# A two-layer decoder kernel: experts tile by tile at both ends of layer C, two experts' first layer in three F32R products

## The chip, the cores and the metric

The kernel runs on the 8 cores of one Trainium2 chip. Each core takes 4 of the 32 sequences of the batch and computes the whole network for them; the cores exchange nothing. A core has TensorE (matrix products, from SBUF into PSUM), VectorE, ScalarE and GpSimd for everything else, and SyncE, which here only starts DMAs. The metric is the device time of the slowest core in microseconds, as the median of several runs. Two dies hold four cores each (0 to 3 and 4 to 7).

## The reference

The input x is (32, 64, 128), with a context of the same shape. Six sublayers follow one another, each with a residual sum and a layer normalisation. The letters are those of the kernel.

```python
x = _layernorm(x + _L0_attn_ref(x, ...))          # A: linear attention, elu + 1 features
x = _layernorm(x + _L0_xattn_ref(x, ctx, ctx, ...))  # B: cross attention, causal mask
x = _layernorm(x + _L0_ffn_ref(x, ...))           # C: experts
x = _layernorm(x + _L1_attn_ref(x, ...))          # D: self-attention with rope
x = _layernorm(x + _L1_xattn_ref(ctx, x, ...))    # E: cross attention, relative bias
x = _layernorm(x + _L1_ffn_ref(x, ...))           # F: one expert of 8, gelu
```

C and F in full:

```python
weights = softmax(x @ gate_w + gate_b)            # C: 4 routed experts, top 2
shared = (relu(x @ sw1 + sb1) @ sw2 + sb2).sum(over 2 shared experts) / 2
routed = sum over the top 2 of weight * (relu(x @ rw1[e] + rb1[e]) @ rw2[e] + rb2[e])
probs = softmax(xf @ Wr.T)                        # F: router over 8
y = (gelu(xf @ W1[7] + b1[7]) @ W2[7] + b2[7]) * probs[:, 7:8]
```

Each expert has a hidden width of 512 over 128 features. All 6 experts of C are computed for all tokens.

## The kernel before

A core's 256 tokens are two tiles of 128 (t = 0, 1), tokens on the partitions after a normalisation and features on the partitions after a transposition. Five programs, one for each engine, are written out by hand; each engine runs its instructions in the order in which they stand there, and waits on semaphores that others count up. So the order of the text is the order of the work, and an instruction that waits holds up all behind it on its engine.

SyncE and, for one piece, ScalarE start all input DMAs at the beginning, in the order of need: xT, the row of biases (behind a memset of GpSimd), pack A (the weights of A's query product, the block mask, the identity), context, pack B, x, the key mask, two experts, pack C, five experts, the second-layer biases and the table of the relative bias.

An attention layer (`attention_body`, once for each engine) goes: scores into four PSUM banks, `maximum` and `shift` on VectorE, `exponentiate` on ScalarE, `turn_probs` (transposition) on TensorE, copies out by ScalarE and VectorE, `attend`, `divide_heads` on VectorE, `turn_heads`, `take_headsT` on ScalarE, `project_out`. Then `collect` and `variance` on VectorE, the root either by logarithm and exponent on ScalarE (`deviation`, the pairs of `BY_LOG`) or by a power on GpSimd (`BY_POWER`), `normalize` on VectorE, `turn_x` on TensorE, `take_xT` on ScalarE. `keep_busy` are products with zeros that nobody reads.

C runs over 24 blocks, four for each of 6 experts. `hidden(f, j)` is a block's first layer for both tiles at once (256 columns) into one of three PSUM banks, `activate` on ScalarE takes it out, `output(f, j, t)` is its second layer for one tile. `hidden_half` is the first layer for one tile; with it the first four blocks are done, first for tile 0 (`first_tile`), then for tile 1, so that tile 0 needs no normalised tile 1. The others follow for both tiles, the first layer three blocks ahead of the second. The gate of C is a product per tile; ten small steps on VectorE (`gate_step`) make weights of it, and between the second and the third ScalarE takes an exponent (`take_gate`). VectorE adds each expert's output to y_C (`add_sum_C`), and the last expert's sums are followed by the normalisation.

Into layer D, `open_rotated` puts the biases of q, k and of their turned twins into PSUM, `project_rotated` adds the products, `rope_products` and `rope_sum` on VectorE make the rotated q and k, and ScalarE and GpSimd mask the keys by head (`mask_keys`, `mask_turned_keys`). GpSimd also adds the key mask to the relative bias for E (`add_key_mask`, two large operations, when the table has landed), in the midst of C.

F has one expert, 4 blocks, tile 0 first. Its router is a product of the normalised x per tile, `router_shift` on VectorE, an exponent on GpSimd (`exponentiate_gate`), `router_weight` on VectorE. The output of the last normalisation leaves by two DMAs.

## Time and profile before

| | |
|---|---|
| median of 3 runs | 90.22 us (89.84 to 90.22) |
| the profiled execution's own time | 90.18 us |
| its span, slowest core (core 2) | 88.0 us |
| spans of the cores | 87.2 to 88.0 us |
| TensorE busy | 79.5 us, 90% of the span |
| VectorE, ScalarE, GpSimd busy | 52.9, 47.8, 23.7 us |
| mean granted TensorE clock, by core | 0.990 to 1.000 |
| input DMAs | the last one lands at 28.6 us on core 2 |

The span runs from a core's first to its last instruction; the time also holds what lies around it, 2.2 us here. "Busy" of TensorE holds pipelined products and is no measure of how near it is to its peak. An instruction row gives its start and its length in microseconds, and in brackets how long the engine had been idle ahead of it and who ended that. A group of rows is only shown where the prediction uses it, further down.

### The profile page before, as it was taken

The page shows a single profiled execution, that of the slowest core. Times are in us where ns is not written, and L with a number is a line of the kernel's source. Part 1 is how long each engine was busy: PE and PEld are TensorE (multiplying, and loading weights), DVE is VectorE, ACT ScalarE, POOL GpSimd, SP SyncE. Part 2 cuts the span into 40 slices and gives each one's busy share as a digit, 9 for nine tenths or more (in the row PEclk, how much of TensorE's full clock was granted, in tenths as well). Part 3 has the DMA queues.
Part 4 walks back from the last instruction along what each step waited for, and adds up shares of the span by engine and source line. Part 5 has one row for each costly group of instructions (what it writes and reads, how often), then busy time and mean ns, then how long its engine had stood idle before and what let it go on. Part 6 is the DMA issues. An engine that isn't in the chain of part 4 may idle for free.

```text
span 88.0 us, 1860 instructions; the slowest of 8 cores (87.2 to 88.0 us)
## 1 busy us (share of the span) xinstructions
PE 79.5 (90%) x692; PEld 58.8 (67%) x692; DVE 52.9 (60%) x162; ACT 47.8 (54%) x122; POOL 23.7 (27%) x32
## 2 busy tenths in 40 slices
PE   6999996999989999999999998999989899999900
PEld 2595463347959899999999985347852278778700
DVE  0205899798734049952102758697765998742870
ACT  4115076479345655646464226969754488554850
POOL 7401156000002695000000025995000000227810
PEclk9999999999999999999999999999999999999999
DMA  1789899999995000000000000000000000000002
GB/s 13 129 220 257 229 281 272 300 346 331 255 134 205 2 0 0 4 0 0 7 0 0 0 0 0 0 0 7 0 0 0 0 0 7 0 0 0 0 0 60
DMA packets 3049, 6.73 MB, mean 77 GB/s; under 512 B 353, under 2 KB 1633, under 8 KB 3042
## 3 DMA queue, kind: packets, MB, share of 16 engines
q1 hardware_dynamic: 2754, 6.44, 27.4%
q10 hardware_dynamic: 288, 0.20, 0.7%
q8 instruction: 5, 0.08, 0.4%
q14 instruction: 2, 0.02, 0.0%
HBM read 6.50 MB, written 0.13 MB: 75 GB/s over the span
## 4 chain that ended last, share of the span: by engine, by line
PE 76%; DVE 11%; ACT 5%; issue 2%; POOL 2%; ACTq 0%; POOLq 0%
PE ps_s L559 10%; PE ps_m L459 7%; PE ps_s L575 6%; PE ps_s L418 5%; PE ps_s L305 4%; PE ps_t L432 4%; PE ps_m L575 4%; PE ps_s L550 3%; PE ps_t L575 3%; DVE row_max L987 3%; PE ps_m L470 3%; PE ps_m L305 2%; POOL g_exp L1206 2%; DVE heads L931 2%; DVE shifted L1001 2%
## 5 line engine op out<-in xcount | busy, mean ns | idle before, releaser
L792 ACT ACTIVATE shifted<-ps_s,pc 128x256 f32<-128x256 f32 (+1 forms) x36 | 14.5, 426 | 11.4 <-PE ps_s L559 7.6
L1189 POOL TENSOR_TENSOR rstd<-var_eps,minus_half 128x1 f32<-128x1 f32 x7 | 4.1, 584 | 48.5 <-DVE var_eps L944 48.5
L559 PE MATMUL ps_s<-xT,w_ff 128*128 128x256 f32 x40 | 11.9, 380 | 0.0
L987 DVE TENSOR_REDUCE row_max<-ps_s 128x16 f32<-128x1024 f32 x6 | 7.3, 1220 | 1.8 <-PE ps_s L418 1.7
L575 PE MATMUL ps_s<-w_ff,shifted 128*128 128x128 f32 x48 | 8.0, 280 | 0.0
L1001 DVE TENSOR_TENSOR shifted<-ps_s,row_max 128x512 f32<-128x512 f32 x12 | 7.7, 685 | 0.2
L575 PEld LDWEIGHTS ps_s<-w_ff,shifted 128*128 128x128 f32 x48 | 7.4, 191 | 0.6
L753 ACT ACTIVATE probs<-shifted 128x512 f32<-128x512 f32 x9 | 5.5, 631 | 2.4 <-DVE shifted L1001 2.3
L559 PEld LDWEIGHTS ps_s<-xT,w_ff 128*128 128x128 f32 x40 | 6.1, 192 | 0.0
L432 PE MATMUL ps_t<-pa,probs 128*128 128x128 f32 x36 | 5.7, 281 | 0.2
L432 PEld LDWEIGHTS ps_t<-pa,probs 128*128 128x128 f32 x36 | 4.0, 140 | 2.3 <-ACT probs L753 1.9
L550 PE MATMUL ps_s<-xT,w_ff 128*128 128x128 f32 x32 | 5.4, 291 | 0.1
L418 PE MATMUL ps_s<-k_heads_B,qT 64*64 64x512 f32 x32 | 4.8, 610 | 0.7 <-ACT qT L737 0.4
L1240 POOL TENSOR_TENSOR rel_keys<-rel,key_neg 128x1024 f32<-128x1024 f32 x2 | 4.7, 2358 | 1.7 <-DMA rel<-in_rel_table 1.7
L575 PEld LDWEIGHTS ps_m<-w_ff,shifted 128*128 128x128 f32 x32 | 4.8, 191 | 0.4
L575 PE MATMUL ps_m<-w_ff,shifted 128*128 128x128 f32 x32 | 4.9, 274 | 0.0
L305 PE MATMUL ps_s<-nothing 128*128 128x512 bf16 x10 | 4.0, 554 | 0.9 <-POOL nothing L1244 0.9
L550 PEld LDWEIGHTS ps_s<-xT,w_ff 128*128 128x128 f32 x32 | 4.2, 191 | 0.6 <-ACT shifted L792 0.4
L575 PE MATMUL ps_t<-w_ff,shifted 128*128 128x128 f32 x32 | 4.5, 280 | 0.1
L575 PEld LDWEIGHTS ps_t<-w_ff,shifted 128*128 128x128 f32 x32 | 4.1, 191 | 0.3 <-ACT shifted L792 0.3
L1094 DVE SCALAR_TENSOR_TENSOR y_C<-ps_m,g_weights,y_C 128x128 f32<-128x128 f32 x4 | 1.2, 347 | 4.5 <-PE ps_m L575 4.5
L772 ACT COPY probsT<-ps_t 128x512 f32<-128x512 f32 x6 | 3.5, 587 | 0.7 <-PE ps_t L432 0.4
(185 smaller groups left out, 165.3 us busy)
## 6 DMA issues: line engine op xcount, KB each, us to landing
w_ff<-in_w_experts SPq DMA_DIRECT2D x7, 512.0 KB, 12.9
pc<-in_pack_c SPq DMA_DIRECT2D x1, 605.0 KB, 10.8
rel<-in_rel_table SPq DMA_DIRECT2D x2, 256.0 KB, 17.1
b<-in_b_rows SPq DMA_DIRECT2D x1, 448.0 KB, 17.3
pb<-in_pack_b SPq DMA_DIRECT2D x1, 289.5 KB, 5.4
pa<-in_pack_a SPq DMA_DIRECT2D x1, 204.5 KB, 4.9
pb<-in_pack_b SPq DMA_DIRECT2D x1, 128.5 KB, 4.8
xT<-in_xT SPq DMA_DIRECT2D x1, 128.0 KB, 3.0
```

Of the source, the lines that this page charges most:

```text
L305: pe.matmul(bank_[:], nothing[:].broadcast_to([P, P]), nothing[:].broadcast_to([P, 512]), start=True, stop=True)
L418: mm = pe.matmul(ps_s[t][half][batch(b), :], q[rows_, batch(b)], k_heads[lay.name][rows_, t * BT + b, :, :], start=False, stop=True, skip_ ...
L432: mm = pe.transpose(ps_t[half][:, i * P:(i + 1) * P], probs[:, t, first:first + 2, :], ident)
L459: mm = pe.matmul(ps_m[t][batch(b), i * 2 * HV:(i + 1) * 2 * HV], probsT[:, t, i, batch(b)], v_heads[lay.name][:, t * BT + b, i, :], start= ...
L550: pe.matmul(h_bank[j % 3][:, tok(t)], w1(expert(f, 0), j), xT[:, 1 + 3 * f, tok(t)], start=True, stop=True).then_inc(s_mm1, 1)
L559: pe.matmul(h_bank[j % 3][:, 0:N], w1(e, j % FB), xT[:, 1 + 3 * f, :], start=True, stop=True)\
L575: pe.matmul(acc_bank[group][t][:, t * D:(t + 1) * D], h[:, (f * C_BLOCKS + j) % RING, tok(t)], w2(e, j % FB), start=first and t == 0 and g ...
L753: act.activation(probs[:, t, some, :], shifted[:, t, some, :], ACT.Exp, scale=HD**-0.5 if lay is not LAYER_E else 1.0).then_inc(s_exp, 1)
L792: act.activation(h[:, k % RING, some], h_bank[j % 3][:, some], ACT.Relu if f == 0 else ACT.Gelu, bias=W("C_b1" if f == 0 else "F_b1")[:, j ...
L987: dve.tensor_reduce(row_max[:, t, :], ps_s_tile[t][:].rearrange("p (h k) -> p h k", k=S), AX.X, ALU.max)\
L1001: dve.tensor_tensor(shifted[:, t, some, :], ps_s[t][half][:].rearrange("p (h k) -> p h k", k=S), row_max[:, t, some].unsqueeze(2).broadcas ...
L1240: pool.tensor_tensor(rel_keys[:, t, :, :], rel[:], key_neg[:, t, :].unsqueeze(1).broadcast_to([P, H, S]), ALU.add)\
```

## The change

- **Start.** The first 129 columns of pack A's second part (query weights and their bias) come by a DMA of their own, started before the row of biases; the rest follows where all of it stood.
- **Attention.** The `keep_busy` products in the attention bodies are gone, except those in the scores of E. In B, VectorE normalises tile 0 ahead of dividing the heads of tile 1, ScalarE copies its transposition ahead of the heads, and TensorE starts C's blocks of tile 0 ahead of B's last `project_out`.
- **C.** The first 8 blocks (APART, the shared experts) run tile by tile, and so do the last 4 (from TOGETHER on); the 12 between run for both tiles.
- **F32R.** For the second and third routed expert, VectorE splits the first-layer weights (`split_weight`) and the normalised x (`split_input`) into a rounded high part and a low part in F32R, and `hidden` makes three F32R products of them (high x high, low x high, high x low) in place of one F32 product.
- **Into D.** One of the four bias products is gone: VectorE adds that bias in `rope_products(0, 0)`, in two instructions. The others stand between transpositions and projections, and the rope steps come in another order.
- **Last router.** For tile 1 the logits come from the sum before its normalisation: `centre_gate` (in D) takes the mean out of the router's weights, `turned_sum` makes the transposed sum, `gate_raw` the logits, and `router_shift` scales by 1/deviation.

On VectorE, between the last normalisation of B (x_new, tile 1) and the gate of C (g_max), nothing stands before:

```order
-L936 BN_STATS stats<-ps_m 128x6
-L940 BN_AGGR mean_var<-stats 128x2
-L944 TENSOR_SCALAR var_eps<-mean_var 128x1
-L951 TENSOR_SCALAR x_new<-ps_m,mean_var,rstd 128x128
-L1044 TENSOR_REDUCE g_max<-ps_m 128x2
-L1045 TENSOR_TENSOR g_shifted<-ps_m,g_max 128x2x4
```

and now, in the same place, the splits of two experts' weights (w_ff) stand ahead of the gate and those of x behind it:

```order
+L1053 TENSOR_SCALAR x_new<-ps_m,mean_var,rstd 128x128
+L1217 CAST w_hi<-w_ff 128x512
+L1219 TENSOR_TENSOR w_lo<-w_ff,w_hi 128x512
+L1217 CAST w_hi<-w_ff 128x512
+L1219 TENSOR_TENSOR w_lo<-w_ff,w_hi 128x512
+L1165 TENSOR_REDUCE g_max<-ps_m 128x2
+L1166 TENSOR_TENSOR g_shifted<-ps_m,g_max 128x2x4
+L1224 CAST x_hi<-xT 128x128
+L1226 TENSOR_TENSOR x_lo<-xT,x_hi 128x128
```

Four whole-width instructions moved in ahead of the two gate steps.

On ScalarE, over C (shifted<-ps_s is the activation of a block, g_exp the gate's exponent, log_var and rstd the deviation of tile 0 for layer D), before:

```order
-L792 ACTIVATE shifted<-ps_s,pc 128x128 x4
-L792 ACTIVATE shifted<-ps_s,pc 128x256
-L832 ACTIVATE g_exp<-g_shifted 128x2x4
-L792 ACTIVATE shifted<-ps_s,pc 128x256 x19
-L726 ACTIVATE log_var<-mean_var,eps 128x1
-L728 ACTIVATE rstd<-log_var 128x1
```

and now:

```order
+L881 ACTIVATE shifted<-ps_s,pc 128x128 x4
+L926 ACTIVATE g_exp<-g_shifted 128x2x4
+L881 ACTIVATE shifted<-ps_s,pc 128x128 x4
+L881 ACTIVATE shifted<-ps_s,pc 128x256 x12
+L881 ACTIVATE shifted<-ps_s,pc 128x128 x4
+L806 ACTIVATE log_var<-mean_var,eps 128x1
+L808 ACTIVATE rstd<-log_var 128x1
+L881 ACTIVATE shifted<-ps_s,pc 128x128 x4
```

The gate's exponent stands amid tile 1's first blocks, and the deviation of tile 0 now stands ahead of tile 1's last four activations.

On TensorE, at the end of C (ps_t<-w_ff,shifted are the last expert's outputs, ps_t<-pa,x_new a transposition, the L400 rows the bias products), before:

```order
-L559 MATMUL ps_s<-xT,w_ff 128x256
-L575 MATMUL ps_t<-w_ff,shifted 128x128 x8
-L400 MATMUL ps_m<-row 128x128 x2
-L400 MATMUL ps_s<-row 128x128 x2
-L400 MATMUL ps_m<-row 128x128 x2
-L362 MATMUL ps_t<-pa,x_new 128x128
```

and now:

```order
+L597 MATMUL ps_s<-xT,w_ff 128x128
+L631 MATMUL ps_t<-w_ff,shifted 128x128 x4
+L597 MATMUL ps_s<-xT,w_ff 128x128 x3
+L631 MATMUL ps_t<-w_ff,shifted 128x128
+L597 MATMUL ps_s<-xT,w_ff 128x128
+L631 MATMUL ps_t<-w_ff,shifted 128x128 x3
+L379 MATMUL ps_t<-pa,x_new 128x128
```

All of tile 1's last blocks moved behind tile 0's last output, and no bias product stands between C's end and the first transposition.

The diff, cut to its core:

```diff
         def _(sp):
             sp.dma_start(xT_0[:], xT_in).then_inc(s_xT_in, 16)
+            sp.dma_start(pa[:, FIRST_A:SECOND_A], pack_a[:, FIRST_A:SECOND_A]).then_inc(s_pa_q, 16)
             sp.wait_ge(s_row_zero, 1)
             sp.dma_start(row[0:1, :], rows).then_inc(s_rows, 16)
-            sp.dma_start(pa[:, FIRST_A:], pack_a[:, FIRST_A:]).then_inc(s_pa, 16)
+            sp.dma_start(pa[:, SECOND_A:], pack_a[:, SECOND_A:]).then_inc(s_pa, 16)
...
@@ -498,13 +521,18 @@
                 if following:
                     pe.matmul(ps_s[1][1][:], nothing[:].broadcast_to([P, P]), nothing[:].broadcast_to([P, 512]),
                               start=True, stop=True).then_inc(s_marked, 1)
-                    keep_busy(ps_t[0], 1)
+                    centre_gate()
+                elif lay is LAYER_B:
+                    turn_x(1, 0)
                 else:
-                    keep_busy(ps_t[0], 2 if lay is LAYER_B else 1)
-                if lay is LAYER_E:
                     open_last(0)
                 turn_heads(lay, 1)
                 open_out(lay, 1)
+                if lay is LAYER_B:
+                    first_tile_C()
+                    return
+                if lay is LAYER_E:
+                    open_turned_sum()
                 turn_x(n, 0)
                 project_out(lay, 1)
                 if following:
...
+            def gate_raw():
+
+                pe.wait_ge(s_turned_sum, 1)
+                pe.matmul(logits_F[1], turned_y[:], gate_centred[:], start=True, stop=True).then_inc(s_gate_mm, 1)
...
+            def hidden(j):
+
+                e = expert(0, j)
                 if j % FB == 0:
                     pe.wait_ge(s_w_in[e], 16)
-                pe.wait_ge(s_h, step(f, j - 3))
-                pe.matmul(h_bank[j % 3][:, 0:N], w1(e, j % FB), xT[:, 1 + 3 * f, :], start=True, stop=True)\
+                pe.wait_ge(s_h, step(0, j) - 3)
+                if e in SPLIT:
+                    n, block_ = SPLIT.index(e), slice(j % FB * P, (j % FB + 1) * P)
+                    to = h_bank[(step(0, j) - 1) % 3][:, 0:N]
+                    pe.wait_ge(s_w_lo, n + 1)
+                    pe.wait_ge(s_x_lo, T)
+                    pe.matmul(to, w_hi[:, n, block_], x_hi[:], start=True, stop=False)
+                    pe.matmul(to, w_lo[:, n, block_], x_hi[:], start=False, stop=False)
+                    pe.matmul(to, w_hi[:, n, block_], x_lo[:], start=False, stop=True).then_inc(s_mm1, 1)
+                    return
+                pe.matmul(h_bank[(step(0, j) - 1) % 3][:, 0:N], w1(e, j % FB), xT[:, 1, :], start=True, stop=True)\
                     .then_inc(s_mm1, 1)
...
+            def first_tile_C():
+
+                for j in range(APART):
+                    if j >= LAG:
+                        output(0, j - LAG, 0)
+                    hidden_half(0, j, 0)
+                    if j == 1:
+                        project_out(LAYER_B, 1)
+                    if j == 5:
+                        gate(0, 0)
+                turn_x(1, 1)
+                for j in range(APART - LAG, APART):
+                    output(0, j, 0)
+
...
+            def feed_forward_C():
+
+                for j in range(APART):
+                    if j >= LAG:
+                        output(0, j - LAG, 1)
+                    hidden_half(0, j, 1)
+                    if j == 2:
+                        gate(0, 1)
+                for j in range(APART, TOGETHER):
+                    hidden(j)
+                    for t in range(T):
+                        if t or j - LAG >= APART:
+                            output(0, j - LAG, t)
+                for j in range(TOGETHER, TOGETHER + LAG):
+                    hidden_half(0, j, 0)
                     for t in range(T):
                         output(0, j - LAG, t)
-                for t in range(T):
-                    for j in range(C_BLOCKS - LAG, C_BLOCKS):
-                        output(0, j, t)
+                hidden_half(0, C_BLOCKS - 1, 0)
+                for j in range(TOGETHER, C_BLOCKS):
+                    output(0, j, 0)
+                for j in range(TOGETHER, C_BLOCKS):
+                    hidden_half(0, j, 1)
+                    if j == C_BLOCKS - 2:
+                        output(0, TOGETHER, 1)
+                for j in range(TOGETHER + 1, C_BLOCKS):
+                    output(0, j, 1)
...
-            pe.wait_ge(s_sum_C[T - 1], SHARED_SUM + 3)
-            open_rotated(0, 0)
+            feed_forward_C()
+
+            turn_x(2, 0)
             open_rotated(0, 1)
+            project_rotated(0, 0)
+            project_rotated(0, 1)
             open_rotated(1, 0)
-            turn_x(2, 0)
+            turn_x(2, 1)
             open_rotated(1, 1)
-            project_rotated(0, 0)
-            turn_x(2, 1)
-            project_rotated(0, 1)
             project_rotated(1, 0)
...
+            def feed_forward_C():
+                for j in range(APART):
+                    activate(0, j, t=1)
+                    if j == 3:
                         take_gate()
+                for j in range(APART, TOGETHER):
+                    activate(0, j)
+                for t in range(T):
+                    for j in range(TOGETHER, C_BLOCKS):
+                        activate(0, j, t=t)
+                    if t == 0:
+                        deviation(2, 0)
...
                     maximum(lay, t)
+                    if lay is LAYER_D and t == 0:
+                        rope_sum(1, 1)
                     for half in range(HALVES):
                         shift(lay, t, half)
...
                 variance(n, 0)
-                divide_heads(1, lay)
-                normalize(n, 0, y_sum[0])
+                if lay is LAYER_B:
+                    normalize(n, 0, y_sum[0])
+                    divide_heads(1, lay)
+                else:
+                    divide_heads(1, lay)
+                    normalize(n, 0, y_sum[0])
                 if lay is LAYER_D:
                     seed(1, 0)
                 dve.wait_ge(s_y, lay.tile(1))
                 collect(n, 1, y_sum[1])
                 variance(n, 1)
                 if lay is LAYER_E:
+                    router_maximum(0)
                     router_shift(0)
+                    router_maximum(1)
                 normalize(n, 1, y_sum[1])
+                if lay is LAYER_E:
+                    router_shift(1)
 
...
+                if t:
+
+                    dve.wait_ge(s_rstd_power, BY_POWER.index((4, 1)) + 1)
+                    dve.tensor_scalar(g_shifted[:, t, :], logits_F[t], g_max[:, t:t + 1], rstd[:, t, :], ALU.subtract,
+                                      ALU.mult).then_inc(s_gate, 1)
+                else:
+                    dve.tensor_scalar(g_shifted[:, t, :], logits_F[t], g_max[:, t:t + 1], None, ALU.subtract)\
+                        .then_inc(s_gate, 1)
 
             def router_weight(t):
...
+            def split_weight(e):
+                n = SPLIT.index(e)
+                dve.wait_ge(s_w_in[e], 16)
+                dve.tensor_copy(w_hi[:, n, :], w_ff[:, e, 0:F]).then_inc(s_w_hi, 1)
+                dve.wait_ge(s_w_hi, n + 1)
+                dve.tensor_tensor(w_lo[:, n, :], w_ff[:, e, 0:F], w_hi[:, n, :].bitcast(F32), ALU.subtract)\
+                    .then_inc(s_w_lo, 1)
+
+            def split_input(t):
+                dve.wait_ge(s_xT, normed(1, t))
+                dve.tensor_copy(x_hi[:, tok(t)], xT[:, 1, tok(t)]).then_inc(s_x_hi, 1)
+                dve.wait_ge(s_x_hi, t + 1)
+                dve.tensor_tensor(x_lo[:, tok(t)], xT[:, 1, tok(t)], x_hi[:, tok(t)].bitcast(F32), ALU.subtract)\
+                    .then_inc(s_x_lo, 1)
 
...
                 normalize(2, 0, y_C[:, 0, :])
                 variance(2, 1)
+                rope_products(0, 0)
+                rope_sum(0, 0)
                 normalize(2, 1, y_C[:, 1, :])
...
             attention_body(LAYER_B)
+            for e in SPLIT:
+                split_weight(e)
             for n in range(2):
                 gate_step(n)
+            for t in range(T):
+                split_input(t)
             feed_forward_C()
-            rope_products(0, 0)
-            rope_sum(0, 0)
             rope_products(0, 1)
+            rope_sum(0, 1)
             rope_products(1, 0)
+            rope_sum(1, 0)
             rope_products(1, 1)
-            rope_sum(0, 1)
-            rope_sum(1, 1)
-            rope_sum(1, 0)
```

## Rows read from the trace of the kernel before

**Rows 1.** The page's chain that ended last, share of the span by engine
```profile
PE 76%; DVE 11%; ACT 5%; issue 2%; POOL 2%; ACTq 0%; POOLq 0%
```

**Rows 2.** Stages of core 2: length, then busy us and instructions by engine
```profile
31.00:47.50 16.50, 16.50 (x112) 15.47 (x112) 6.91 (x28) 9.11 (x20) 2.24 (x1) 1.00 0.01 1
```

**Rows 3.** Chain in order of time, core 2: start us, us, what
```profile
20.11 0.21 PE ps_m L305
...
26.40 0.74 PE ps_s L550 x6
...
29.03 0.91 PE ps_s L550 x6
29.95 0.49 PE ps_s L550 x2
...
35.26 0.44 PE ps_s L575 x4
35.70 0.43 PE ps_s L559 x2
...
49.34 0.45 PE ps_m L400 x4
```

**Rows 4.** Instructions in order of time, TensorE's start: start us, us, what
```profile
4.18 0.74 PE L314 MATMUL ps_t<-row 128*128 128x128 f32 x4
...
5.65 0.61 PE L324 MATMUL ps_s<-pa,xT 128*128 128x128 f32 x4
7.11 0.70 PE L328 MATMUL ps_m<-xT,pa 128*128 128x256 f32 x2 [0.85 <-DMA pa<-in_pack_a]
```

**Rows 5.** Instructions in order of time, end of B, tile 0
```profile
24.37 0.20 ACT L728 ACTIVATE rstd<-log_var 128x1 f32<-128x1 f32 x1
...
24.99 0.40 DVE L951 TENSOR_SCALAR x_new<-ps_m,mean_var,rstd 128x128 f32<-128x128 f32 x1
```

**Rows 6.** The page's groups: busy us and mean ns of one, then idle before
```profile
L1001 DVE TENSOR_TENSOR shifted<-ps_s,row_max 128x512 f32<-128x512 f32 x12 | 7.7, 685 | 0.2
```

**Rows 7.** In order of time, GpSimd and VectorE in C: core 0, 1, 2
```profile
29.84 4.66 POOL L1240 TENSOR_TENSOR rel_keys<-rel,key_neg 128x1024 f32<-128x1024 f32 x2 [2.50 <-DMA rel<-in_rel_table]
...
31.69 0.27 DVE L1048 TENSOR_TENSOR g_probs<-g_exp,g_inv 128x8 f32<-128x8 f32 x1
31.99 2.30 DVE L1049 TENSOR_TENSOR g_before<-g_probs 128x32 f32<-128x32 f32 x1
...
27.83 0.41 DVE L951 TENSOR_SCALAR x_new<-ps_m,mean_var,rstd 128x128 f32<-128x128 f32 x1 [0.69 <-POOL rstd L1189]
28.58 4.66 POOL L1240 TENSOR_TENSOR rel_keys<-rel,key_neg 128x1024 f32<-128x1024 f32 x2 [0.78 <-DMA rel<-in_rel_table]
...
32.18 0.16 DVE L1046 TENSOR_REDUCE g_sum<-g_exp 128x2 f32<-128x8 f32 x1 [1.00 <-ACT g_exp L832]
...
32.57 0.69 DVE L1048 TENSOR_TENSOR g_probs<-g_exp,g_inv 128x8 f32<-128x8 f32 x1
```

**Rows 8.** In order of time, ScalarE in C and the end of C
```profile
29.52 1.31 ACT L792 ACTIVATE shifted<-ps_s,pc 128x128 f32<-128x128 f32 x4 [0.59 <-PE ps_s L550]
...
50.03 0.20 ACT L728 ACTIVATE rstd<-log_var 128x1 f32<-128x1 f32 x1
...
50.26 0.35 DVE L951 TENSOR_SCALAR x_new<-y_C,mean_var,rstd 128x128 f32<-128x128 f32 x1
```

**Rows 9.** In order of time, into D: keys masked on ScalarE, scores
```profile
52.88 1.28 ACT L745 ACTIVATE k_heads_D<-qkT,pa 128x128 f32<-128x128 f32 x4 [0.29 <-DVE qkT L982]
...
54.52 1.19 PE L418 MATMUL ps_s<-k_heads_D,qkT 64*64 64x512 f32 x8 [0.28 <-DVE qkT L982]
```

**Rows 10.** In order of time, the router of F and the last sum
```profile
79.31 1.65 POOL L1206 TENSOR_TENSOR g_exp<-base_e,g_shifted 128x8 f32<-128x8 f32 x1
...
81.82 1.65 POOL L1206 TENSOR_TENSOR g_exp<-base_e,g_shifted 128x8 f32<-128x8 f32 x1 [0.85 <-DVE g_sum L1075]
...
84.14 0.35 DVE L1129 SCALAR_TENSOR_TENSOR y_F<-ps_t,g_probs,x_new 128x128 f32<-128x128 f32 x1
```

More of the change, by code:

```diff
@@ L38 @@
 RING = 6
-HALF_BLOCKS = 4
+APART = 2 * F // P
 START_FILL = 7
@@ L852, in _ @@
             attention_body(LAYER_B)
-            feed_forward(0)
-            deviation(2, 0)
+            feed_forward_C()
             take_xT(2, 0)
```

189 lines of the change are left out of this document (112 added, 77 removed).

## The prediction

> **What bounds the kernel now.** I read the share of the chain first, then busy time by stage, then the instructions in order of time at the places that the change touches. TensorE carries 76% of the chain [rows 1], and in the long stretch of layer C it never idles: 16.50 us busy in 16.50 [rows 2]. A block there costs 0.43 us for its first-layer product over both tiles and 0.44 us for its two second-layer products [rows 3], and ScalarE, which takes each block out of PSUM, is busy 9.11 us of the 16.50. Outside that stretch the chain goes through small steps of one tile: a normalisation, a copy, a weight. So the change can gain in three ways: less work on TensorE in C, a wait that ends sooner, a shorter last chain. It can lose where VectorE or ScalarE come to hold up TensorE. The profiled execution took 90.18 us, with a span of 88.0, so 2.2 lie outside the span; the median of the runs is 90.22. I work on core 2, one of the three that end last, in its own times, and add 2.2.
>
> **1. Start.** TensorE's query product waits until 7.11 for the DMA of pack A, though it ended its other work at 5.65 + 4 x 0.11 = 6.10 [rows 4]. The split DMA sends the needed 129 columns ahead of the rest. The product can start at 6.10, and everything behind it follows: up to 1.0 us. But 64 KB now go ahead of the row of biases, for which TensorE waits at 4.18, and VectorE's next steps hang on VectorE itself. Between 0.4 and 0.8; I take -0.65.
>
> **2. End of attention B.** The fills removed stand where TensorE waits anyway for ScalarE's copies; I give them -0.1 in B, -0.1 in E. The x of tile 0 is ready to normalise at 24.37 + 0.20 = 24.57 but waits in VectorE's order until 24.99 [rows 5]. Now it goes first, and the first product of C is behind turn_heads of tile 1 instead of behind project_out, which moves in between. Before, TensorE got through project_out at 26.40 [rows 3]. By the same steps C now starts at 25.93, but still has project_out's 0.22 to do: 0.25 saved. The FFN then runs its tile 0 in 8 blocks without a gap, whereas before the 8 instructions of tile 1's four blocks took 0.91 + 0.49 = 1.40 us instead of 8 x 0.11 = 0.88 [rows 3], and there is more of the kind around the gates: 22.94 us from 26.40 to 49.34, of which 21.9 are work. I take -0.65 more. Halves cost TensorE nothing: 0.11 x 2 x 2 is what a block over both tiles takes.
>
> **3. F32R.** Eight blocks get three products instead of one. The trace has no F32R. An F32 product over 256 columns takes 0.43; a bf16 one over 512 takes 0.21 [rows 3], so one pass over 256 is 0.107. Bounds: three products at a pass each are 0.32 (-0.11 a block, -0.87 in all); three at the F32 price are 1.30 (+6.9 in all). I take the lower, nearest in the number of instructions: the F32 product is two instructions here, these are single. The Trainium skill, "FP8 and Floating Point Precision", section "TensorE Precision Notes", says that reduced-precision FP32 is read and truncated while true FP32 takes four passes; by it the sum would be the -0.87 as well, and no run here shows it yet.
>
> **4. What the split costs VectorE.** Behind the last normalisation of tile 1 VectorE now has four large operations before the gate. A subtraction of 128x512 costs about 0.69 (the shift of that shape [rows 6]); a cast lies between 0.35 (half an element's time) and 0.68 (the same copy into PSUM). With nothing in the way they take 2.1 to 2.7 us and end at about 30.2: TensorE's gate product of tile 1 then ends at about 30.8 (C starts at 25.2, 20 halves of 0.22, two gates of 0.34 and a transposition), so nothing is lost. But something is in the way. GpSimd adds the mask to the relative bias in two operations of 2.33 us each, from 28.58 on core 2 (29.84 on core 0), when the table lands [rows 7]. During these VectorE's additions with two SBUF inputs stand still: of 8 columns, usually 0.17 us, L1048 takes 0.69 on core 2 and ends with GpSimd's second operation; on core 1 L1048 gets through between the two, and the next, L1049, takes 2.30 [rows 7]. So the port changes hands after each instruction: VectorE gets one in, then GpSimd the next. Operations with one SBUF input of a few columns (L1046, 0.16) pass.
>
> Now the place. x_new of tile 1 ends at 27.83 + 0.41 = 28.24 before [rows 7] and 0.44 earlier now, 27.80 (parts 1 and 2). First cast to about 28.2, first subtraction to 28.93; GpSimd, which came at 28.58, goes next, to 31.3. If the second cast is held as well, it runs at 31.3 to 31.7, GpSimd's second operation to 34.0, the second subtraction to 34.7, the two gate steps to 35.1. If it isn't, the second subtraction runs at 31.3 and the gate steps end at 32.45. Which holds a cast of 128x512 the trace doesn't show; what is held there has two full streams, what passes is tiny, and the cast is by size on the side of the first. I take it as held. A slow cast (0.68) comes to the same where GpSimd gets ahead of the first subtraction, due at 28.5 against 28.58.
>
> The Trainium skill, "SBUF — State Buffer", section "Who interferes with whom", says that VectorE's copy, cast and tensor_scalar in a 2-port mode, and two-input instructions against a GpSimd instruction that reads SBUF, share one pair of ports with GpSimd, and whoever is second fully blocks. By that rule the cast is held too; for the two-input half the trace agrees (0.69 and 2.30 instead of 0.17 and 0.19).
>
> Who waits for it: ScalarE. take_gate stands behind block 3 of tile 1 and waits for both gate steps, and behind it stand all further activations. ScalarE is there at 31.75. TensorE has three PSUM banks and three outputs in hand, to about 32.6; block 4's activation comes 0.6 us after the gate, at 35.7. TensorE loses 3.1 us. In the milder case it loses 0.5 on core 2 and up to 0.9 on cores where the table lands later; I take 0.8 for the slowest.
>
> **5. The other end of C.** The last expert runs tile by tile. ScalarE's deviation(2, 0) now stands ahead of tile 1's four activations and waits until VectorE has the variance of tile 0, which needs tile 0's last product. Call that product's end T0: before, with six instructions of 0.11 behind it up to 49.34 [rows 3], 48.67. From there over VectorE's sum and variance to ScalarE's logarithm and exponent, which end at 50.03 + 0.20 [rows 8], it takes 1.56. Then four activations at 0.33 [rows 8], with the last output behind them at T0 + 3.24. Packed tight it would be T0 + 1.76: 1.48 us of stall. And the normalisation of tile 0 isn't early for it: on VectorE it still stands behind tile 1's sum. So x_new of tile 0 ends at T0 + 4.33. Since T0 was 1.76 - 0.67 = 1.09 later in the work before, and x_new ended at 50.26 + 0.35 = 50.61 [rows 8], T0 + 1.94, the loss is 4.33 - 1.94 - 1.09 = +1.30.
>
> **6. Into layer D.** Before, keys are masked from 52.88 and scores start at 54.52, 3.91 behind x_new [rows 9]. Now tile 1's normalisation stands behind the first rope sum on VectorE (x_new + 2.62), its copy on ScalarE (to 3.27) ahead of the keys' masks (1.28), so scores start at +4.68: +0.77. In the body rope_sum(1, 1) stands between the maximum and the shift of tile 0: +0.3 there, of which removed fills give back some: +0.12.
>
> **7. Last router.** Tile 1's logits no longer wait for its normalisation and transposition. Before: GpSimd's exponent of tile 1 runs at 81.82, behind 0.85 us of idleness [rows 10]. Now its input is ready at 80.05, and it starts right behind the first one, at 80.97: -0.85. The last sum, at 84.14, waited for it [rows 10]. TensorE comes 0.6 earlier too (one gate less in front), and so ends at 82.9, before the weights at 83.3. I take -0.83. The added products stand in gaps.
>
> **Sum without any hold of VectorE:** -0.65 - 0.1 - 0.25 - 0.65 - 0.87 + 1.30 + 0.77 + 0.12 - 0.1 - 0.83 = -1.26. I round to -1.1, since the small gains rest on gaps. With the double hold (+3.1): +2.0, so 90.18 + 2.0 = 92.2. The terms of 5 are sure in sign, since they come from the order; that of 4 is the largest and the least sure.
>
> **Rivals.**
> A (forecast): VectorE held twice, 92.2. For it: [rows 7]; core 2 gets its table earliest and is among the slowest. Chance 0.48.
> B: VectorE held once, casts pass: 90.18 - 1.1 + 0.8 = 89.9. For it: one-input operations pass in [rows 7]. Against: these are of 8 columns. Chance 0.23.
> C, on the other side: VectorE isn't held on the slowest core, as the table lands behind the second subtraction. 89.1, faster. The point from which it decides is the landing against 29.4; core 0 has 29.84, core 2 28.58. Chance 0.16.
> D: an F32R product costs two passes, 0.22: eight blocks cost +1.75 instead of -0.87, so 2.6 above B or A: 92.5 or more. Chance 0.09. Its far bound, +6.9, is hardly likely.
> The rest, 0.04, is that steps 5 and 6 are smaller and A's hold as well, near 90.2.
>
> **How the numbers follow.** Below 0.5% (0.45 us) a measurement of this kernel tells nothing from no change. Faster than 89.77: C nearly whole and 0.4 of B, 0.26. Within: half of B, the rest and a little of A, 0.15. Slower: 0.59. The likeliest case's own range is 91.3 to 93.0. The range has to take in B and part of C below: 89.1 to 93.0.
>
> **What would show it.** Right: in the changed trace a cast or subtraction of w_hi, w_lo of over 2 us, or of 1 us twice, ending with GpSimd's operations; ScalarE idle ahead of g_exp; TensorE idle for about 3 us in the middle of tile 1's first blocks; three F32R products within 0.32; 1.5 us of idle TensorE ahead of the last four outputs of C, with the logarithm in ScalarE's place; scores of D 4.7 behind x_new; two exponents on GpSimd back to back. Wrong: casts at 0.35 during GpSimd's operation, or a split that ends ahead of it; then it is 89 to 90.

## The result, and the profile after

The changed kernel takes 101.19 us (median of 4, 100.53 to 102.01) against 90.16 (median of 4, 89.84 to 90.22): ratio 1.126, 95% interval 1.117 to 1.135. It is 11.0 us slower, where I had forecast 2.0, and the time lies outside my range. Some executions fall into a slower state, in which the cores of a die show a lower granted clock; the ratios leave these out, and the traces of e1 and e11 were taken in it (mean clock 0.85 on most cores), so that their rows are not used for sizes. The profiled execution took 100.8 us; the page shows core 7, whose span is 98.7. First the rows of TensorE's granted clock, before and after, then after's chain and two groups of instructions, to be held against [rows 1].

```profile
PEclk9999999999999999999999999999999999999999
```

```profile
PEclk9999999999999995899999999996559999999998
PE 56%; DVE 20%; issue 15%; ACT 5%; POOL 1%; ACTq 0%; POOLq 0%; DVEq 0%
L445 PE MATMUL ps_s<-k_heads_D,qkT 64*64 64x512 f32 x16 | 2.3, 613 | 3.8 <-DVE qkT L1093 3.8
L1093 DVE TENSOR_TENSOR qkT<-rotating 128x128 f32<-128x128 f32 x4 | 5.0, 1240 | 0.1
```

TensorE's share of the chain falls from 76% to 56%, VectorE's rises from 11% to 20%. The clock, at 9 everywhere before, has two holes: from about 37 us (layer C) and from about 67 to 74 us (layer D). And the four rope sums, of which my prediction priced only the moved one, at 0.3, take 5.0 us: 0.29, 0.69, 0.29 and 3.69. VectorE waits 0.43 us for TensorE behind the second one, so only the fourth is of weight.

To see where the time went I cut each core's time at the ends of VectorE's normalisations x_new, which stand in the same order in all kernels. S: start to the first; B1, B2: attention B up to its tile 0 and from there to tile 1; C: to tile 0 behind C; D, E: to tile 0 behind D and behind E; F: to the very last one. Each figure is a difference of start plus duration of two such rows.

| kernel, core | S | B1 | B2 | C | D | E | F |
|---|---|---|---|---|---|---|---|
| before, 2 | 13.07 | 12.32 | 2.85 | 22.37 | 14.44 | 12.02 | 8.97 |
| after, 7 | 12.99 | 11.97 | 3.66 | 26.44 | 21.11 | 11.96 | 8.60 |
| after, 4 | 11.88 | 11.96 | 3.66 | 22.33 | 20.99 | 11.96 | 8.58 |
| keys wait (e2), 7 | 13.64 | 11.97 | 3.66 | 26.46 | 15.45 | 11.96 | 8.60 |
| rel wait (e3), 2 | 12.04 | 11.97 | 3.66 | 22.33 | 21.09 | 11.95 | 8.60 |
| no split (e4), 7 | 12.51 | 11.96 | 3.66 | 22.96 | 19.87 | 11.96 | 8.23 |
| fills in D (e5), 7 | 12.08 | 11.98 | 3.66 | 26.44 | 18.85 | 11.97 | 8.60 |
| both waits (e6), 1 | 12.07 | 11.95 | 3.66 | 22.33 | 15.44 | 11.95 | 8.58 |
| + old end of C (e7), 2 | 11.96 | 11.97 | 3.66 | 20.77 | 15.45 | 11.96 | 8.59 |
| + old order of D (e8), 1 | 12.65 | 11.96 | 3.66 | 20.79 | 15.04 | 11.96 | 8.59 |
| e8 without F32R (e9), 1 | 12.40 | 11.96 | 3.66 | 21.41 | 15.04 | 11.96 | 8.21 |
| e8, parts made but unused (e10), 1 | 12.36 | 11.96 | 3.66 | 21.41 | 15.04 | 11.95 | 8.59 |
| e8, biases ahead, fills in B (e12), 1 | 13.30 | 12.01 | 3.65 | 20.78 | 14.33 | 11.95 | 8.58 |

From before to after: -0.1 (S), +0.5 (B), +4.1 (C), +6.7 (D), -0.1 (E), -0.4 (F), together +10.7, the difference of the spans. So the question is C and, above all, D. The core matters: in after, C is 22.33 to 26.44 and D is 19.78 (core 1) to 22.72 (core 0).

**C: the hold that I forecast, and a clock that I didn't.** The timeline of after's core 7, VectorE, GpSimd, ScalarE's exponential and TensorE around it (columns: start, us, then engine and line, out<-in):

```profile
28.54 0.41 DVE L1217 CAST w_hi<-w_ff 128x512 fp32r<-128x512 f32 x1
28.99 0.69 DVE L1219 TENSOR_TENSOR w_lo<-w_ff,w_hi 128x512 fp32r<-128x512 f32 x1
29.11 5.27 POOL L1389 TENSOR_TENSOR rel_keys<-rel,key_neg 128x1024 f32<-128x1024 f32 x2 [0.93 <-DMA rel<-in_rel_table]
29.60 2.58 DVE L1217 CAST w_hi<-w_ff 128x512 fp32r<-128x512 f32 x1
32.21 2.72 DVE L1219 TENSOR_TENSOR w_lo<-w_ff,w_hi 128x512 fp32r<-128x512 f32 x1
...
35.24 0.21 ACT L926 ACTIVATE g_exp<-g_shifted 128x8 f32<-128x8 f32 x1 [2.58 <-DVE g_shifted L1166]
35.76 0.49 PE L631 MATMUL ps_s<-w_ff,shifted 128*128 128x128 f32 x2 [2.16 <-ACT shifted L881]
36.31 0.76 PE L615 MATMUL ps_s<-xT,w_ff 128*128 128x256 f32 x2
37.28 1.06 PE L615 MATMUL ps_s<-xT,w_ff 128*128 128x256 f32 x2
```

The second cast and subtraction take 2.58 and 2.72 us instead of 0.41 and 0.69, beside GpSimd's two operations. GpSimd is held too, its pair takes 5.27 instead of 4.66 [rows 7]. ScalarE waits 2.58 us, TensorE 2.16. Then TensorE comes out slow: its product over 256 columns takes 1.06 instead of 0.60, half clock (1.2 of 2.4 GHz). A core of this kernel without a hold has 0.60 there. The Trainium skill, "TensorE: Matmul & The Clock Gate", section "Part 1: The HAM clock gate (the "warmup" mystery)", says that an idle TensorE falls to 1.2 GHz; with 2.16 us of idleness ahead of the slow products this core's trace agrees. Core 4, on which GpSimd came behind the split, has a C of 22.33, so hold and clock cost 4.1 us.

The two can be told apart, because the clock doesn't fall on every core. In the run e2 below, which leaves C as it is, core 6 idles as long and comes out at full speed:

```profile
34.98 0.49 PE L631 MATMUL ps_s<-w_ff,shifted 128*128 128x128 f32 x2 [2.18 <-ACT shifted L881]
35.31 0.39 PE L597 MATMUL ps_s<-xT,w_ff 128*128 128x128 f32 x2
35.53 0.60 PE L615 MATMUL ps_s<-xT,w_ff 128*128 128x256 f32 x2
```

Its C is 24.78, that of e2's core 3, with the same 2.18 us of idleness and products of 1.06, is 26.45, and core 0 without a hold has 22.34. So the hold costs 2.44 us and the slow clock, where it comes, 1.67 more. What decides whether it comes, no run here shows.

**D: a hold of the same kind, which I had not priced at all.** The same view, a later stretch:

```profile
60.06 1.05 POOL L1380 TENSOR_TENSOR k_heads_D<-qkT,pa 128x512 f32<-128x512 f32 x1 [1.41 <-DVE qkT L1093]
61.19 1.23 DVE L1098 TENSOR_REDUCE row_max<-ps_s 128x16 f32<-128x1024 f32 x1 [0.87 <-PE ps_s L445]
62.24 3.63 POOL L1371 TENSOR_TENSOR k_heads_B<-kT_E,pa 128x2048 f32<-128x2048 f32 x1
62.33 3.69 DVE L1093 TENSOR_TENSOR qkT<-rotating 128x128 f32<-128x128 f32 x1
65.94 1.27 DVE L1112 TENSOR_TENSOR shifted<-ps_s,row_max 128x512 f32<-128x512 f32 x2
66.07 1.19 PE L445 MATMUL ps_s<-k_heads_D,qkT 64*64 64x512 f32 x8 [3.82 <-DVE qkT L1093]
66.71 1.17 ACT L841 ACTIVATE probs<-shifted 128x512 f32<-128x512 f32 x2 [4.06 <-DVE shifted L1112]
67.39 1.97 PE L459 MATMUL ps_t<-pa,probs 128*128 128x128 f32 x8
```

The fourth rope sum, 0.29 us of work with two SBUF inputs, starts 0.09 us into GpSimd's 3.63 us masking of E's keys and ends just behind it. Both shifts, the second tile's scores, all of ScalarE and TensorE stand behind it. All eight cores show 3.69 or 3.70. Before, the sums stood together and ended at 54.86, and the masking came at 57.13. The Trainium skill, "SBUF — State Buffer", section "Who interferes with whom", says that such an instruction and a GpSimd instruction that reads SBUF contend for a pair of ports that they share, and that this is an exclusive lock; the trace agrees, 3.69 against 0.29. I had used this rule in C and didn't ask it in D, where the change moved the sum.

### The profile page after: what moved, and what is told of

The parts are those of the page before. It is cut to its first block, busy times and chain, and to the rows that moved or that the text cites. A ratio compares the mean times of both kernels' runs of the same rounds, so it can differ in the third digit from the quotient of the medians.

```text
span 98.7 us, 1928 instructions; the slowest of 8 cores (93.3 to 98.7 us)
## 1 busy us (share of the span) xinstructions
PE 80.7 (82%) x705; PEld 62.3 (63%) x705; DVE 62.5 (63%) x171; ACT 50.1 (51%) x132; POOL 24.5 (25%) x33
## 4 chain that ended last, share of the span: by engine, by line
PE 56%; DVE 20%; issue 15%; ACT 5%; POOL 1%; ACTq 0%; POOLq 0%; DVEq 0%
PE ps_t L631 4%; PE ps_m L486 4%; PE ps_s L322 4%; DVE qkT L1093 4%; PE ps_s L597 4%; PE ps_t L459 4%; PE ps_m L631 4%; PE ps_s L631 4%; PE ps_s L445 4%; DVE w_lo L1219 3%; DVE w_hi L1217 3%; PE ps_s L615 3%; DVE row_max L1098 2%; PE ps_m L497 1%; DVE shifted L1112 1%
## 5 line engine op out<-in xcount | busy, mean ns | idle before, releaser
L881 ACT ACTIVATE shifted<-ps_s,pc 128x128 f32<-128x128 f32 (+1 forms) x44 | 16.4, 396 | 9.9 <-PE ps_s L597 4.4
L597 PE MATMUL ps_s<-xT,w_ff 128*128 128x128 f32 x64 | 11.4, 280 | 0.0
L631 PE MATMUL ps_s<-w_ff,shifted 128*128 128x128 f32 x48 | 9.5, 302 | 2.2 <-ACT shifted L881 2.2
L597 PEld LDWEIGHTS ps_s<-xT,w_ff 128*128 128x128 f32 x64 | 9.1, 192 | 0.3 <-ACT shifted L881 0.2
L459 PE MATMUL ps_t<-pa,probs 128*128 128x128 f32 x36 | 6.9, 334 | 0.9 <-ACT probs L841 0.6
L459 PEld LDWEIGHTS ps_t<-pa,probs 128*128 128x128 f32 x36 | 4.8, 167 | 4.1 <-ACT probs L841 4.0
L631 PE MATMUL ps_t<-w_ff,shifted 128*128 128x128 f32 x32 | 5.3, 288 | 1.2 <-ACT shifted L881 1.2
L1389 POOL TENSOR_TENSOR rel_keys<-rel,key_neg 128x1024 f32<-128x1024 f32 x2 | 5.3, 2652 | 0.9 <-DMA rel<-in_rel_table 0.9
L445 PE MATMUL ps_s<-k_heads_D,qkT 64*64 64x512 f32 x16 | 2.3, 613 | 3.8 <-DVE qkT L1093 3.8
L1093 DVE TENSOR_TENSOR qkT<-rotating 128x128 f32<-128x128 f32 x4 | 5.0, 1240 | 0.1
```

Of the source, the lines that this page charges most:

```text
L445: mm = pe.matmul(ps_s[t][half][batch(b), :], q[rows_, batch(b)], k_heads[lay.name][rows_, t * BT + b, :, :], start=False, stop=True, skip_ ...
L459: mm = pe.transpose(ps_t[half][:, i * P:(i + 1) * P], probs[:, t, first:first + 2, :], ident)
L597: pe.matmul(h_bank[(mine - 1) % 3][:, tok(t)], w1(expert(f, j), j % FB), xT[:, 1 + 3 * f, tok(t)], start=True, stop=True).then_inc(s_mm1, 1)
L631: pe.matmul(acc_bank[group][t][:, t * D:(t + 1) * D], h[:, (f * C_BLOCKS + j) % RING, tok(t)], w2(e, j % FB), start=first and f == 0 and ( ...
L881: act.activation(h[:, k % RING, some], bank_[:, some], ACT.Relu if f == 0 else ACT.Gelu, bias=W("C_b1" if f == 0 else "F_b1")[:, j:j + 1]) ...
L1093: dve.tensor_tensor(qkT[:, t, 1 - i, :], rotating[:, t, i, 0, :], rotating[:, t, i, 1, :], ALU.add)\
```

## Experiments

My theory (H): two holds by GpSimd, each with idle time and then half clock behind it, are nearly all of the 11 us. Rivals: the new orders cost by themselves (O in D, T at the end of C), the split is too long by itself (W), and the clock falls because the fills, the `keep_busy` products, are gone (K).

**e1, e2: the hold in D, taken away in two ways.**

```diff
-                for t in range(T):
-                    maximum(lay, t)
-                    if lay is LAYER_D and t == 0:
-                        rope_sum(1, 1)
+                if lay is LAYER_D:
+                    rope_sum(1, 1)
+                for t in range(T):
+                    maximum(lay, t)
```

> The changed kernel with one edit: VectorE's fourth rope sum of layer D stands ahead of the first maximum, not behind it. Theory H (held sum, then slow clock): the sum, 0.29 us of work, takes 3.69 us because it starts 0.09 us into GpSimd's masking of E's keys (3.63 us); the shifts and the second tile's scores stand behind it, and TensorE comes out of the idle time at half clock. With the sum ahead it ends before that masking starts: 3.4 us less in D, and about 2.2 us more from the clock, so about 95.6 us. Rival O (the order): the rope work behind the products costs by itself, the masking holds some other operation instead; gain under 1 us. Rival K (clock from the removed fills): the clock falls between 66 and 74 us all the same, gain 3.4 us, 97.8 us.

```diff
+            pool.wait_ge(s_rope_q, T)
             mask_keys("E", slice(0, HH))
```

> The changed kernel with one wait more: GpSimd starts the masking of E's keys only when all four rope sums are done; VectorE's order stays. Theory H: as for the sum ahead of the maximum, about 95.6 us; the fourth sum takes 0.29 us where it stands. Rival O: VectorE's order is what costs, so the time stays near 101, as the sum still stands between the maximum and the shift. Rival G: the later masking (its end moves by about 0.4 us) delays E's scores; it ends near 67, and E's scores stand 10 us behind, so nothing is expected.

Measured: 94.95 us (ratio to before 1.050, 1.045 to 1.054) and 95.35 (1.058, 1.054 to 1.062). Expected were 95.6. With GpSimd waiting, VectorE's order unchanged, core 0:

```profile
57.52 0.28 DVE L1093 TENSOR_TENSOR qkT<-rotating 128x128 f32<-128x128 f32 x1
57.88 3.63 POOL L1371 TENSOR_TENSOR k_heads_B<-kT_E,pa 128x2048 f32<-128x2048 f32 x1 [0.41 <-DVE qkT L1093]
```

The sum takes 0.28 where it stands; D falls from 19.8 to 22.7, by core, to 15.44 or 15.45 on all eight. So it is the hold and not the order (O falls), and the clock behind it comes back without a fill (K falls for D). What is left of D, 1.0 us over before, is the order.

**e3, e4: the hold in C.**

```diff
                 pool.wait_ge(s_key_neg, 1)
+                pool.wait_ge(s_sum_C[T - 1], SHARED_SUM)
                 for t in range(T):
                     pool.tensor_tensor(rel_keys[:, t, :, :], rel[:],
```

> The changed kernel with one wait more: GpSimd adds the mask to the relative bias only when VectorE has finished the shared sum of layer C, so that the weight split runs beside no GpSimd operation. Theory H: the second cast and subtraction (2.58 and 2.72 us) fall to 0.42 and 0.69; ScalarE's wait of 2.58 us ahead of the gate's exponential and TensorE's of 2.16 us go, and with the idle time the half clock behind it, worth 1.3 us: about 97.6 us. Rival W (the split is too long by itself): ScalarE still waits over 1 us, gain under 1 us. Rival K: the clock falls all the same, gain 2.2, 99.0 us.

```diff
-        SPLIT = (NS + 1, NS + 2)
+        SPLIT = ()
...
-            for t in range(T):
-                split_input(t)
```

> The changed kernel without the F32R parts: the two experts' first layer is one F32 product again, VectorE splits nothing; all else stays. Theory H: C loses the stall and the slow clock (3.5 us) but pays 8 blocks x 0.07 to 0.11 us more for products: 98.2 us, that is 0.6 us above the run in which GpSimd waits. Rival R (the split's products don't pay): the same time as that run or below it.

Measured: 98.46 us (97.24 to 100.07) and 98.31 (97.6 to 99.91). With GpSimd waiting, core 2:

```profile
28.65 0.42 DVE L1217 CAST w_hi<-w_ff 128x512 fp32r<-128x512 f32 x1
29.10 0.69 DVE L1219 TENSOR_TENSOR w_lo<-w_ff,w_hi 128x512 fp32r<-128x512 f32 x1
31.61 0.20 ACT L926 ACTIVATE g_exp<-g_shifted 128x8 f32<-128x8 f32 x1
```

No wait is left ahead of g_exp, and C falls to 22.33. W and, for C, K fall. But the time came out 0.9 above the expectation, and the two runs are equal, where I expected F32R to be 0.6 ahead. In the segments it is: C 22.33 with, 22.96 without, on the cores without a pause. F takes back 0.37 of it (8.60 with, 8.23 without). The rest is hidden by the cores that end last. Core 7 of e3 has no hold in C (22.34) but a D of 22.50; core 2 of e4 has a D of 22.44 and a B1 of 12.87. On both TensorE ran at half clock for longer than on their neighbours, whose D is 19.80 to 21.74 and 19.87 to 21.15. And some cores have a pause in C, here core 0 of after:

```profile
28.59 0.38 PE L597 MATMUL ps_s<-xT,w_ff 128*128 128x128 f32 x1 [1.52 <-issue]
```

It stands between the two instructions of one product, block 4 of tile 0, where no semaphore is waited for; it is 1.52 us on cores 0 and 5 of after, 0.43 on core 6, none on the others, always at this instruction. It counts where such a core ends last, which in the traces of after, e3 and e4 it doesn't.

**e5: hold and clock parted.** TensorE gets fills in D's idle time; the hold stays.

```diff
             masks(LAYER_D, 1)
+            keep_busy(ps_m[0], 14)
```

> The changed kernel with 14 products of zeros on TensorE (512 columns, 0.21 us each) ahead of D's second scores, where it idles for 3.8 us; nothing else moves. It parts the held sum from the slow clock. Theory H: the hold of 3.69 us stays, but the stretch from the first shift (66 us) to D's first statistics (74.2 us), 8.26 us at 0.66 of the clock, falls towards the 6.10 us of before: 99.0 us. Rival S (the slow stretch isn't the clock but the order of D's body): it stays 8.3 us and the time 101.

Measured: 98.54 us (98.46 to 98.92). D is 18.85 or 18.86 on every core; on core 7 that is 2.26 less, on core 1 it would be 0.9 and on core 0 3.9. After's core 7 over 66 to 74.2 us shows what went away (the columns: stretch and its length, busy time and count of TensorE, its weight loads, VectorE, ScalarE and GpSimd, then the granted clock, here 0.58; in e5 it is 1.00 from 65 to 74 us):

```profile
66.00:74.20 8.20, 7.99 (x65) 6.48 (x65) 5.39 (x10) 5.21 (x11) 0.00 (x0) 0.58 0.01 2
```

So the hold itself is 18.85 - 15.45 = 3.4 us and the slow clock 2.26 on core 7, 0.9 to 3.9 over the cores. Rival S falls: D's body is at full speed once the clock is.

**e6 to e8: the repairs together, one by one.** e6 has both waits. e7 adds the end of C of before: the last expert over both tiles on TensorE too (not shown), ScalarE's deviation behind all activations. e8 adds D's order of before; with it `rope_sum(1, 1)` leaves `attention_body`, TensorE turns tile 1's x ahead of `project_rotated(0, 1)`, and GpSimd's wait ahead of E's keys goes, as the sums come first anyway. The core of both:

```diff
-TOGETHER = C_BLOCKS - FB
+TOGETHER = C_BLOCKS
...
-                    for j in range(TOGETHER, C_BLOCKS):
-                        activate(0, j, t=t)
-                    if t == 0:
-                        deviation(2, 0)
+                deviation(2, 0)
```

```diff
                 variance(2, 1)
-                rope_products(0, 0)
-                rope_sum(0, 0)
                 normalize(2, 1, y_C[:, 1, :])
...
+            rope_products(0, 0)
+            rope_sum(0, 0)
             rope_products(0, 1)
-            rope_sum(0, 1)
             rope_products(1, 0)
-            rope_sum(1, 0)
             rope_products(1, 1)
+            rope_sum(0, 1)
+            rope_sum(1, 1)
+            rope_sum(1, 0)
```

> The changed kernel with both GpSimd waits: rel_keys behind the shared sum of C, the masking of E's keys behind the rope sums. Theory H: the two holds with the idle time and the half clock behind each are the whole excess over small order costs. By the traces: C without a hold is 0.4 us longer than before, D 1.0 us, E and F 0.4 us shorter: 90.2 + 1.0 = 91.2 us, TensorE's clock at 0.99 in spite of the removed fills. Rival K (the removed fills let the clock fall): granted clock still under 0.97 and over 93 us.

> As both waits, and the last expert of C runs over both tiles again, its outputs tile by tile, ScalarE's deviation of D's norm behind all activations (the end of before). Theory H with my step 5: the tile-wise end costs 1.3 to 1.5 us, so 89.8 us. Rival T (the tile-wise end pays by an earlier first tile): the time stays or rises, 91 us or more.

> As the run before in this call, and layer D starts in the order of before: VectorE normalises tile 1 ahead of the rope work, the four rope sums stand together ahead of the first maximum, TensorE turns tile 1's x early; GpSimd's wait ahead of E's keys is left out, as the sums stand ahead of it. Kept of the change: split DMA, tile-wise start of C, F32R products, the bias columns of the rope, the router. Theory H with my step 6: 1.0 us less in D, 88.8 us, below the kernel before. Rival T: the rope order pays, nothing or a loss.

Measured: 92.78 (1.025, 1.022 to 1.028), 90.23 (1.000, 0.998 to 1.002), 89.81 (0.994, 0.991 to 0.996). With both waits the clock is 0.989 to 1.000 on all cores, without the removed fills, so K falls for C and D. For attention B it isn't excluded: there one core of e4 (core 2, B1 12.87) and one of e5 (core 3, 12.96) ran at half clock for a while, where the others have 11.96, and none of before's eight did. The 1.6 us that e6 lies above its expectation are explained in part: C is 23.84 on core 0 (pause 1.25 there) and 22.33 or 22.34 on five others, but core 4, as long as core 0, has no pause and a start S of 14.46. The old end of C gives 22.33 - 20.77 = 1.56 (T falls), the old order of D 0.41 of the 1.0, less than the 1.0 that I expected of e8. e8 is 0.6% faster than the kernel before.

**e9, e10: what F32R is worth, and what it costs in F.** e9 is e8 with SPLIT empty; e10 is e8 with the parts made on VectorE and the F32 product kept (`if e in SPLIT` made false in hidden).

> The kernel with all three repairs, without the F32R parts: the two experts' first layer as one F32 product, no split on VectorE. By the blocks' periods (0.80 against 0.877 us) the parts save 8 x 0.077 = 0.62 us in C, so C should be 0.6 us longer, from 20.8 to 21.4. Theory F: the parts cost something else where, for in the run without them F took 8.22 us and in all others 8.59; then F falls by 0.37 and the whole is only 0.25 us longer than with them: 90.1 us. Rival: F stays at 8.59, 90.4 us.

> As the run before in this call, but VectorE still splits the weights and the input; TensorE doesn't use the parts and multiplies in F32. It tells which engine's added instructions make F longer: 8.59 us if VectorE's, 8.22 if TensorE's. C as without the parts, 21.4 us, in either case, since the split is hidden once GpSimd waits.

Measured: 89.84 (0.995, 0.993 to 0.998) and 91.05 (1.006, 1.002 to 1.010). C is 21.41 without F32R on most cores, 20.79 with: 0.62 saved, as the periods say. F is 8.21 without the split and 8.59 with the split made but unused: it is VectorE's added instructions that cost 0.38 in F, two layers behind them. The place is the last sum (after, then e4; VectorE and TensorE):

```profile
93.24 1.11 PE L631 MATMUL ps_t<-w_ff,shifted 128*128 128x128 f32 x8
94.09 0.21 DVE L1211 TENSOR_SCALAR g_probs<-g_exp,g_inv 128x1 f32<-128x1 f32 x1
94.83 0.35 DVE L1277 SCALAR_TENSOR_TENSOR y_F<-ps_t,g_probs,x_new 128x128 f32<-128x128 f32 x1 [0.52 <-PE ps_t L631]
```

```profile
88.03 1.11 PE L631 MATMUL ps_t<-w_ff,shifted 128*128 128x128 f32 x8
88.88 0.21 DVE L1211 TENSOR_SCALAR g_probs<-g_exp,g_inv 128x1 f32<-128x1 f32 x1
89.24 0.35 DVE L1277 SCALAR_TENSOR_TENSOR y_F<-ps_t,g_probs,x_new 128x128 f32<-128x128 f32 x1 [0.15 <-PE ps_t L631]
```

TensorE and the weight are at the same distance in both, but the sum starts 0.48 us behind TensorE's last product in after and 0.10 in e4. All kernels with the split have three transfers in the page's instruction queue q14, those without it (before, e4, e9) have two. That fits instructions that reach VectorE late, but no row shows a fetch at that moment, so the mechanism stays open. Between e8 and e9 nothing is left that a measurement tells (89.81, 89.84). e10 lies above the 90.4 that e8 and 0.62 make. C is 22.1 on four of its cores: cores 0 and 6 have a pause of 0.43, cores 4 and 5 none but a few blocks of 1.06 us instead of 0.88, at mean clocks of 0.984 and 0.986. Why these come in this run is open.

**e11, e12: the rest of D, and the pause.** e11 is e8 with TensorE's bias products ahead of the turning of x; e12 adds four of the six fills that attention B had before.

```diff
-            turn_x(2, 0)
-            open_rotated(0, 1)
-            project_rotated(0, 0)
-            turn_x(2, 1)
-            project_rotated(0, 1)
-            open_rotated(1, 0)
-            open_rotated(1, 1)
+            open_rotated(1, 0)
+            open_rotated(0, 1)
+            open_rotated(1, 1)
+            turn_x(2, 0)
+            project_rotated(0, 0)
+            turn_x(2, 1)
+            project_rotated(0, 1)
```

```diff
+                if lay is LAYER_B:
+                    keep_busy(ps_m[0], 2)
                 turn_probs(lay, 0, 0)
```

(and one fill on either side of the next `turn_probs`.)

> The kernel with all three repairs (and F32R), and TensorE's other three pairs of bias products for the rope stand ahead of the turning of x, in the 1.3 us in which it waits for VectorE's normalisation. D starts with scores 4.63 us behind x_new, against 3.91 before; expected 0.6 to 0.7 us less: D 14.4, 89.2 us. Rival: the three wait for layer C's sums and hold up the turning of x; then no gain.

> As the run before in this call, with attention B's fills of before put back (4 products of zeros of 512 columns). Theory I: in several kernels with the tile-wise start of C TensorE pauses for 0.15 to 1.5 us between the two instructions of one product, block 4 of tile 0, where no wait stands: its instructions arrive late while the weights' DMA runs. Then the pause, if there is one, moves by 8 instructions to an earlier product of C. Forecast for the fills themselves: 0 to 0.1 us longer. Rival: the pause stays at block 4, so it is not the place in the instruction stream.

Measured: 89.36 (0.986, 0.982 to 0.991) and 88.65 (0.983, 0.980 to 0.985). In e12, core 1, TensorE does the biases while VectorE normalises:

```profile
48.32 0.61 PE L427 MATMUL ps_m<-row 128*128 128x128 f32 x4
48.76 1.06 PE L427 MATMUL ps_s<-row 128*128 128x128 f32 x8
49.40 0.34 DVE L1045 TENSOR_SCALAR x_new<-y_C,mean_var,rstd 128x128 f32<-128x128 f32 x1
49.80 0.33 PE L379 MATMUL ps_t<-pa,x_new 128*128 128x128 f32 x1
53.65 1.19 PE L445 MATMUL ps_s<-k_heads_D,qkT 64*64 64x512 f32 x8 [0.28 <-DVE qkT L1085]
```

The scores start 3.91 us behind x_new, as before [rows 9], and D is 14.33, so the bias products were worth 0.71. No core of e12 has the pause, C is 20.77 to 20.80; the fills cost 0.05 in B. Theory I said that the pause would move to an earlier product, and it didn't. That the fills took it away is not shown: in e8 it was 0.15 us on one core of eight, and e11, without these fills, shows none on any core, though at a lower clock. The times behind the ratios overlap, 88.34 to 89.6 in e11 and 88.48 to 89.03 in e12. What the pause is stays open. e12 has the lowest median here, 1.5 us below before.

## Why the prediction was wrong

The direction came true, and so did the double hold in C; the size was off by 9 us, and the greater part of it comes from D, where I had forecast no hold. Step by step, for core 7, which ended last:

- **Step 6 is the one that failed.** It priced VectorE's and TensorE's new order in D at +0.89, and the two waits' run shows +1.00 for it (scores start 60.00 - 55.06 = 4.94 behind x_new, forecast 4.68). But I gave the moved rope sum 0.3 us and asked only what it delays, not what runs on GpSimd where it now stands. It was held for 3.4 us (e1, e2), and the half clock of TensorE cost 2.26 more (e5). Both terms stood at nothing in my sum. The rows for it were there: the masking's 3.63 us right behind the first maximum, and the very rule that I had applied in C.
- **Step 4** had the mechanism right, both halves of it: casts and subtractions held twice, g_exp at 35.24 (forecast gate steps to 35.1), the landing of the table deciding per core, as core 4 shows. TensorE idled 2.16 us, and the hold cost 2.44, not 3.1. What the step lacked is the slow clock behind it, 1.67 us. The term was +3.1 and measured +4.1.
- **Step 5**, +1.30, measured 1.56 (e7).
- **Step 3**, -0.87, measured -0.62. In a block of after's core 4 (TensorE):

```profile
40.32 0.36 PE L611 MATMUL ps_s<-x_hi,w_hi 128*128 128x256 f32 x1
40.52 0.28 PE L612 MATMUL ps_s<-x_hi,w_lo 128*128 128x256 f32 x1
40.64 0.28 PE L613 MATMUL ps_s<-x_lo,w_hi 128*128 128x256 f32 x1
40.76 0.60 PE L631 MATMUL ps_m<-w_ff,shifted 128*128 128x128 f32 x4
```

  The second and third product follow at 0.12, one pass each, as I took it; but the first holds its successor for 0.20. The block is 0.80 long instead of 0.877 [rows 3]. And 0.38 came back in F (e9, e10), which no step had.
- **Step 7**, -0.83, measured 8.21 - 8.97 = -0.76 without the split, -0.38 with it.
- **Step 2**: B1 is 0.35 shorter, but tile 1's normalisation comes 0.81 later behind two half blocks, and up to C's end all of B and the tile-wise start yield 37.54 - (11.96 + 3.66 + 21.41) = 0.51 (e9), where the terms said 1.0. One reason: I had counted C's 22.94 us from 26.40, the modelled end of project_out's last product, but C's first product had already started at 26.24:

```profile
26.24 0.90 PE L550 MATMUL ps_s<-xT,w_ff 128*128 128x128 f32 x6
```

  That is worth 0.16 of it; the rest isn't traced. On some cores the pause of up to 1.5 us comes on top.
- **Step 1**, -0.65, measured nothing: S is 12.2 to 13.1 on before's cores and 11.9 to 14.5 on after's, with medians of 12.8 in both. I read one core. On before's core 7 TensorE came to the query product late by itself, its first products at half clock:

```profile
4.70 1.06 PE L316 MATMUL ps_s<-row 128*128 128x128 f32 x4
6.70 0.60 PE L328 MATMUL ps_m<-xT,pa 128*128 128x256 f32 x2
```

There the DMA was not what ended last, and the slowest core counts.

Sum of what was measured, against before: step 1 0, step 2 -0.5, step 3 -0.25 with F, step 4 +4.1, step 5 +1.56, step 6 +1.0 + 3.4 + 2.26, step 7 -0.76, together +10.8 of the 10.7 between the spans. The time left the range because step 6 had no bound for a hold and no step had a term for the clock.

## What to carry to other kernels

When a change moves a VectorE instruction with two SBUF inputs, look up what GpSimd does at the new place, for each moved instruction and not only for the new ones: it costs up to the whole of GpSimd's instruction, and a wait on GpSimd's side repaired it; E and F stayed as long as they were. Price a stall of TensorE like the two here (2.2 and 3.8 us) twice, once for the idleness and once for the half clock, and give the second a range, as the cores of one run differ in it. And read a start-up wait, or any wait on a DMA, on all cores before taking it as a gain.

## What the runs showed beside the forecast

- Of two cores of one run with a stall of 2.18 us each, one lost 1.67 us more at half clock and the other kept its full clock. The stall of 3.82 us was followed by a loss of 0.9 to 3.9 us, by core; 14 products of zeros in it gave all of that back.
- The cast of the weights, with one SBUF input, is held like the subtraction: 2.58 us instead of 0.42. No trace of before could show that.
- Making parts on VectorE in C, used or not, delays VectorE's last sum in F by 0.38 us.
- TensorE pauses for 0.15 to 1.5 us inside a product, on some cores, always at the same instruction. Why is open.
